# Softmax weights as the stationary operand, and a second norm taken by tokens

### What is the reference?

```python
scores = jnp.einsum('bqhrd,bkhd->bhrqk', q, k) * scale
scores = jnp.where(causal, scores, jnp.finfo(scores.dtype).min)
probs = jax.nn.softmax(scores, axis=-1)
y = jnp.einsum('bhrqk,bkhd->bqhrd', probs, v)
attn = y.reshape(Bq, Tq, N_HEADS * HEAD_DIM) @ wo
x = _layernorm(x + attn)
h = jax.nn.silu(_tlin(x, w1_w, w1_s)) * _tlin(x, w2_w, w2_s)
h = jax.nn.gelu(_tlin(h, h1_w, h1_s), approximate=False)
h = jax.nn.gelu(_tlin(h, h2_w, h2_s), approximate=False)
return _layernorm(x + _tlin(h, w3_w, w3_s))
```

### What was edited?

In the attention stage a 128x128 block of exponentials (keys by queries) becomes the stationary operand, and the values of those keys with a column of ones behind them, 33 columns, move; blocks above the diagonal are left out. The result has tokens on the partitions, 32 values and the sum beside each other for each head. VectorE takes the reciprocal of the sums and multiplies, four fp32 transposes per group of heads turn y back for the output projection, and ScalarE copies it out of PSUM. The logarithm and exponential that made the reciprocal before are gone, as are the key sums as separate products.

In the feed-forward stage the output scale is applied by VectorE together with the residual (`whole`), so the w3 weights stay exact and the last layer takes two products per block in place of three; the two centring products, the variance products and the two spreading products go. Four transposes bring tokens to the partitions, VectorE takes mean and variance by its batch-norm instructions, subtracts and scales, and four transposes turn the tile back (`turn`, `turn_back`). The order lists are new, and scores are looked ahead by five items in place of four.

```diff
+    LOOK = 5
+    order = (("mx", "v", "t", "nm", "mx", "te", "st", "vl", "mx", "st", "o", "mx", "oa", "q", "mx", "qh", "st", "mx",
+               "st", "rc", "ql", "pv", "mx", "st", "mx", "st", "k", "st", "mx", "kh", "pv", "x", "kl", "ya", "st",
+               "mx", "st", "mx", "sqr", "pv", "pv", "st", "st", "yb", "mx", "var", "rstd"),
+             ("mx", "st", "nm", "q", "mx", "st", "qh", "mx", "pv", "st", "norm", "mx", "st", "mx", "st", "t", "st",
+               "ql", "mx", "mx", "st", "k", "mx", "te", "kh", "st", "st", "mx", "kl", "pv", "ya", "mx", "mx", "pv",
+               "pv", "xr", "st", "yb", "mx", "st"))
...
-        bank_y, bank_den = bank_pv
+        sums_by_token = [bank[:, 0:2 * R * (L + 1)].rearrange("p (i h l) -> p i h l", i=2, h=R) for bank in bank_pv]
...
-            def key_sums(b, m):
+            def values(b, par, m):
 
                 g, j = groups[m]
                 wait(pe, s_diag, NP * b + m + 1)
                 if j == 0:
-                    wait(pe, s_den_ln, G * b + g)
-                for h in range(R):
-                    last = mm(bank_den[h * L:(h + 1) * L, j * P:T], ones[:], probs_of(j)[:, h, :],
-                              start=(j == 0), stop=(j == NI - 1))
-                last.then_inc(s_den, 1)
-
-            def values(b, par, m):
-
-                g, j = groups[m]
-                wait(pe, s_diag, NP * b + m + 1)
-                if j == 0:
-                    wait(pe, s_y, G * b + g)
-                for h in range(R):
-                    last = mm(bank_y[h * L:(h + 1) * L, j * P:T], vs[:, par, j, g, :], probs_of(j)[:, h, :],
-                              start=(j == 0), stop=(j == NI - 1))
+                    wait(pe, s_y, 2 * (G * b + g))
+                for i in range(j, NI):
+                    for h in range(R):
+                        last = mm(sums_by_token[i // 2][:, i % 2, h, :], probs_of(j)[:, h, (i - j) * P:(i - j + 1) * P],
+                                  vs[:, par, j, g, :], start=(j == 0 and i % 2 == 0 and h == 0), stop=(j == i),
+                                  skip_group_check=True)
                 last.then_inc(s_pv, 1)
+
+            def turn_y(b, g):
+
+                wait(pe, s_y, 2 * (G * b + g + 1))
+                wait(pe, *((s_ys, G * b + 1) if g else (s_lnv, b)))
+                for i in range(NI):
+                    last = nc.tensor.transpose(bank_b[:, i * P:(i + 1) * P], y_tok[:, i].rearrange("p h l -> p (h l)"),
+                                               unit[:])
+                last.then_inc(s_y_turned, 1)
...
-                wait(pe, s_y, G * (n + 1))
...
-            def layer_d(t, par):
-                wait(pe, f_y, t)
-                mm(bank_d[:], center[:], x_hi[:, par, :], start=True, stop=False)
-                mm(bank_d[:], center[:], x_lo[:, par, :], start=False, stop=False)
+            def layer_d(t):
+                wait(pe, f_whole, t)
                 for kc in range(FC):
                     wait(pe, f_cl, FC * t + kc + 1)
-                    last = three(bank_d[:], w3_hi[:, kc, :], w3_lo[:, kc, :], c_hi[kc], c_lo[kc],
-                                 start=False, stop=(kc == FC - 1))
+                    last = layer(bank_d[:], w3_hi[:, kc, :], w3_lo[:, kc, :], c_hi[kc], c_lo[kc],
+                                 start=(kc == 0), stop=(kc == FC - 1))
                 last.then_inc(f_d, 1)
 
-            def f_variance(t):
-
-                wait(pe, f_sq, t + 1)
-                wait(pe, f_r, t)
+            def turn(t):
+
+                wait(pe, f_whole, t + 1)
+                wait(pe, f_y, t)
                 if isinstance(t, int) and t == 0:
                     pe.wait_ge(s_lnv, NB)
                 for j in range(NI):
-                    last = mm(bank_v[:, j:j + 1], sq[:, j * P:(j + 1) * P], mean_of[:, 0:1], start=True, stop=True)
-                last.then_inc(f_var, 1)
-
-            def f_spread(t):
-
-                wait(pe, f_i, t + 1)
-                mm(bank_v[:], mean_exact[:], diag_hi[:], start=True, stop=False)
-                mm(bank_v[:], mean_exact[:], diag_lo[:], start=False, stop=True).then_inc(f_w, 1)
+                    last = nc.tensor.transpose(bank_v[:, j * P:(j + 1) * P], whole_f[:, j * P:(j + 1) * P], unit[:])
+                last.then_inc(f_turned, 1)
+
+            def turn_back(t):
+
+                wait(pe, f_scaled, t + 1)
+                for j in range(NI):
+                    last = nc.tensor.transpose(bank_v[:, j * P:(j + 1) * P], by_token[:, j * P:(j + 1) * P], unit[:])
+                last.then_inc(f_back, 1)
 
             def tile(t, par, before, left):
-                layer_b(t, 0)
+                for c in range(FC - 1):
+                    layer_b(t, c)
                 if two_before(t):
-                    f_spread(t - 2)
-                layer_b(t, 1)
-                layer_b(t, 2)
+                    turn_back(t - 2)
                 if before:
-                    layer_d(t - 1, 1 - par)
-                layer_b(t, 3)
+                    layer_d(t - 1)
+                layer_b(t, FC - 1)
                 if before:
-                    f_variance(t - 1)
+                    turn(t - 1)
...
-            def denominator_ln(b, g):
-                wait(act, s_den, NP * b + NI * (g + 1))
-                wait(act, s_y, G * b + g)
-                A(rden[:], bank_den[:], ACT.Ln).then_inc(s_den_ln, 1)
-
-            def denominator(b, g):
-                wait(act, s_den_ln, G * b + g + 1)
-                A(rden[:], rden[:], ACT.Exp, scale=-1.0).then_inc(s_rden, 1)
+            def y_evac(b, g):
+                wait(act, s_y_turned, G * b + g + 1)
+                wait(act, s_o, b)
+                A(ys[:, g, :], bank_b[:], ACT.Copy).then_inc(s_ys, 1)
...
-            def square(t):
-                wait(act, f_d, t + 1)
-                wait(act, f_var, t)
-                A(sq[:], bank_a[:], ACT.Square).then_inc(f_sq, 1)
-
-            def rstd_evac(t):
-                wait(act, f_w, t + 1)
-                A(rstd[:], bank_b[:], ACT.Copy).then_inc(f_r, 1)
+            def result(t, par):
+                wait(act, f_back, t + 1)
+                wait(act, f_store[par], 8 * (t - par) + 16)
+                A(y_out[par], bank_b[:], ACT.Copy).then_inc(f_y, 1)
...
-                if b == 0 and k == 6:
-
-                    for c in range(FC):
-                        prep(V.tensor_tensor(w3[:, c, :], w3[:, c, :], s3_row[:], ALU.mult))
-                if b == 0 and k == 7:
-                    prep(V.tensor_reduce(w3_mean[:], w3, AX_X, ALU.add))
-                    prep(V.tensor_scalar(w3_mean[:], w3_mean[:], 1.0 / P, None, ALU.mult))
-                if b == 0 and k == 8:
-                    for c in range(FC):
-                        prep(V.tensor_scalar(w3[:, c, :], w3[:, c, :], w3_mean[:, c:c + 1], None, ALU.subtract))
...
-            def normalise(b, g, par):
-                wait(dve, s_pv, NP * b + NI * (g + 1))
-                wait(dve, s_rden, G * b + g + 1)
-                wait(dve, s_o, b)
-                V.tensor_tensor(ys[:, g, :], bank_y[:], rden[:], ALU.mult).then_inc(s_y, 1)
+                    elif what in ("ya", "yb"):
+                        normalise(b, k, what == "yb")
+
+            def normalise(b, g, half):
+
+                wait(dve, s_pv, NP * b + NI * g + 2 * (half + 1))
+                tokens = slice(2 * half, 2 * half + 2)
+                V.reciprocal(rden[:, tokens, :], sums_by_token[half][:, :, :, L]).then_inc(s_rden, 1)
+                wait(dve, s_rden, 2 * (G * b + g) + half + 1)
+                wait(dve, s_y_turned, G * b + g)
+                V.tensor_tensor(y_tok[:, tokens], sums_by_token[half][:, :, :, 0:L],
+                                rden[:, tokens, :].unsqueeze(3).to_broadcast([P, 2, R, L]), ALU.mult).then_inc(s_y, 1)
...
+            def whole(t):
+                wait(dve, f_d, t + 1)
+                wait(dve, f_turned, t)
+                V.scalar_tensor_tensor(whole_f[:], bank_a[:], s3[:, 0:1], x1[:, bass.ds(value(t * T), T)], ALU.mult,
+                                       ALU.add).then_inc(f_whole, 1)
+
+            def token_moments(t):
+
+                wait(dve, f_turned, t + 1)
+                for j in range(NI):
+                    V.bn_stats(out=token_sums[:, j, :], in_=bank_b[:, j * P:(j + 1) * P]).then_inc(f_sums, 1)
+                wait(dve, f_sums, NI * (t + 1))
+                V.memset(gate[:, 2:3], 0.0)
+                for j in range(NI):
+                    V.bn_aggr(out=moments[:, j, :], in_=token_sums[:, j, :]).then_inc(f_moments, 1)
...
-            def on_diagonals(t):
+            def scale(t):
                 wait(dve, f_n, NEWTON_STEPS * (t + 1))
-                V.tensor_copy(y_hi[:], newton_y[:]).then_inc(f_yh, 1)
-                wait(dve, f_yh, 2 * t + 1)
-                V.tensor_tensor(y_lo[:], newton_y[:], y_hi[:].bitcast(F32), ALU.subtract).then_inc(f_yh, 1)
-                wait(dve, f_yh, 2 * t + 2)
```

(200 more changed lines are left out.)

4 lines of the change are left out of this document (removed), and 5 rows, old and new, of the table order.

### Where does the old version spend its time?

How to read it: one execution, slowest core, us unless ns; L and a number is a source line. 1 busy time by engine, 2 the same in 40 slices (tenths; PEclk the granted TensorE clock), 3 DMA queues, 4 the chain that set the end, 5 groups by cost and what they waited for, 6 DMA issues and landing times.

```text
span 927.5 us, 18018 instructions
## 1 busy us (share of the span) xinstructions
PE 876.2 (94%) x5186; PEld 591.8 (64%) x5186; DVE 652.9 (70%) x1825; ACT 565.6 (61%) x1005; POOL 289.7 (31%) x572
## 2 busy tenths in 40 slices
PE   5888899999999999999999689999999999999994
PEld 4545456656665656565654368777777777777773
DVE  3778987777777778777783356777777777777753
ACT  2134656676666666666766476666666666666662
POOL 1012323233242333333323323333333333333331
PEclk8579999999999999999999899999999999999998
DMA  5322423333232322323310000000000000000000
GB/s 161 81 75 60 107 67 74 79 69 75 74 83 67 90 61 67 90 67 83 69 48 14 1 1 1 12 12 11 11 11 11 11 11 11 11 11 11 12 12 23
DMA packets 30163, 42.89 MB, mean 46 GB/s; under 512 B 9648, under 2 KB 10800, under 8 KB 29872
## 3 DMA queue, kind: packets, MB, share of 16 engines
q1 hardware_dynamic: 28928, 42.05, 17.4%
q10 hardware_dynamic: 1200, 0.41, 0.2%
HBM read 12.54 MB, written 4.19 MB: 18 GB/s over the span
## 4 chain that ended last, share of the span: by engine, by line
PE 61%; issue 17%; POOL 11%; DVE 6%; ACT 3%; DMA 1%; POOLq 1%; SPq 1%; DVEq 0%; ACTq 0%
PE bank_max L569 10%; PE bank_s L601 8%; PE bank_pv L622 8%; PE bank_pv L611 7%; POOL qs L477 7%; PE bank_pv L691 5%; PE bank_pv L692 5%; PE bank_b L670 3%; POOL newton_t L473 3%; PE bank_a L502 2%; PE bank_a L504 2%; PE bank_a L503 2%; PE bank_max L573 2%; PE bank_a L528 1%; DVE mx L1044 1%
## 5 line engine op out<-in xcount | busy, mean ns | idle before, releaser
L836 ACT ACTIVATE probs<-bank_s 128x512 f32<-128x512 f32 (+1 forms) x352 | 183.5, 557 | 151.5 <-PE bank_s L601 148.8
L691 PE MATMUL bank_pv<-qs,h_hi 128*128 128x512 f32 x512 | 205.9, 402 | 3.0 <-POOL qs L477 2.1
L692 PE MATMUL bank_pv<-qs,h_hi 128*128 128x512 f32 x512 | 202.7, 396 | 0.0
L1048 DVE CUSTOM_DVE_ANT_0 bank_max<-bank_max,max_mask 128x384 f32<-128x384 f32 (+1 forms) x256 | 157.7, 637 | 49.1 <-issue 45.5
L569 PE MATMUL bank_max<-ks,qs 96*128 96x256 f32 (+2 forms) x512 | 158.3, 368 | 15.8 <-DVE mx L1044 6.6
L569 PEld LDWEIGHTS bank_max<-ks,qs 96*128 96x128 f32 x512 | 96.2, 200 | 75.1 <-DVE mx L1048 41.3
L601 PE MATMUL bank_s<-qs,ks 98*128 98x512 f32 (+1 forms) x352 | 140.6, 430 | 2.4 <-ACT probs L836 2.3
L909 ACT ACTIVATE tmp<-bank_pv,sh 128x512 f32<-128x512 f32 x128 | 88.1, 688 | 75.9 <-PE bank_pv L692 54.4
L440 POOL TENSOR_TENSOR gate<-mean_of 128x1 f32<-128x1 f32 x128 | 25.6, 200 | 339.8 <-ACT probs L836 339.8
L691 PEld LDWEIGHTS bank_pv<-qs,h_hi 128*128 128x128 f32 x512 | 96.6, 189 | 34.5 <-POOL qs L477 11.3
L692 PEld LDWEIGHTS bank_pv<-qs,h_hi 128*128 128x128 f32 x512 | 96.7, 189 | 21.8
(11 more groups left out here) (190 smaller groups left out, 1461.8 us busy)
## 6 DMA issues: line engine op xcount, KB each, us to landing
qs<-q_hi SPq DMA_DIRECT2D x252, 64.0 KB, 2.0
x_f<-xT_dram SPq DMA_DIRECT2D x32, 256.0 KB, 2.7
qs<-q_lo SPq DMA_DIRECT2D x128, 64.0 KB, 2.0
out_dram<-tmp SPq DMA_DIRECT2D x16, 256.0 KB, 2.0
qs<-nmT SPq DMA_DIRECT2D x64, 8.0 KB, 1.9
tmp<-h1T_dram SPq DMA_DIRECT2D x1, 1024.0 KB, 5.1
tmp<-h2T_dram SPq DMA_DIRECT2D x1, 1024.0 KB, 5.1
tmp<-wqT_dram SPq DMA_DIRECT2D x1, 512.0 KB, 3.4
```

What stands on the lines that cost most here:

```text
L691: mm(dst, w_hi, m_hi, start=start, stop=False)
L692: return mm(dst, w_hi, m_lo, start=False, stop=stop)
L836: A(probs_of(j)[:, h:h + n, :], bank_s[k % 2][:, 0:n * width_of[j]].rearrange("p (h t) -> p h t", h=n), ACT.Exp).then_inc(s_exp, 1)
L1048: V.tensor_tensor_reduce(scores, scores, max_mask[:, T - width:T], 1.0, LOWEST, ALU.add, ALU.max, mx[:, at:at + 1]).then_inc(s_mx, 1)
```

### How long did it take before?

| | |
|---|---|
| time, median of 3 runs | 933.26 us (928.91 to 933.76) |
| profiled execution: its own time, its span | 929.19 us, 927.5 us |
| mean granted TensorE clock | 0.966 |
| TensorE busy | 876.2 us (94%) |
| TensorE weight loads busy | 591.8 us (64%) |
| VectorE busy | 652.9 us (70%) |
| ScalarE busy | 565.6 us (61%) |
| GpSimd busy | 289.7 us (31%) |

### Faster or slower?

Slower: a run takes 33.8% more time than it did.

The kernel with the change takes 1249.1 us (median of 4 runs, 1242.4 to 1250.3) against 933.5 us: 1.338 times as long, 95% interval 1.331 to 1.344. TensorE is still the engine that sets the pace.

A forecast was written before the change was run, and what follows sets the result against it. The prediction took TensorE's own time per batch in attention as the bound. It summed +113 (products), +22 (turning y) and -20 us (feed-forward) to +115 us, and took 1045 us, range 1000 to 1095.

The forecast's parts named there:

- The step that failed: Attention stage: TensorE sets the pace, busy in 377.0 of 380 us at a granted clock of 1.00.
- The price of a pass: Attention's new fp32 products: the weight load costs, 0.105 us a pass; fewer columns won't help.
- +113 us for the products: Attention: 80 weight loads take 8.4 us per group of four heads, 3.5 us more, over 32 groups.
- +22 for turning y: Attention: four added transposes per group, estimated at 0.7 us, cost +22 us.
- -20 for the later layers: Feed-forward: a tile loses 1.9 us of products and 0.8 us of variance, gains about 1.4 us of transposes: -1.3 us.
- some idle time may be absorbed: TensorE: some of its idle may be absorbed, while new waits on the turned y may cost; no size given.
- The way named to the other side: Attention: short-column passes overlap weight loads at 0.055 us, new products 4.4 us a group, time near 895 us; chance of faster 0.07.

### Why was the prediction wrong?

**Main cause.** Most of the 316 us that the change lost were lost because its short products let TensorE's granted clock fall to the lower of its two levels (1.2 in place of 2.4 GHz) for much of the attention stage, while the engine was busy all the time. With only the moving values padded from 33 to 64 columns, and the same number of weight loads, the kernel took 1030.3 us in place of 1249.1, and the clock in attention went from 0.70 to 1.00. So 219 us of the loss go with the clock. Another 116 us are the rest of the new attention stage at nearly full clock, its weight loads above all (1030.3 against 914.4 us with the attention stage of before and the new later layers), and the new later layers give 19 us back (914.4 against 933.0 us, the kernel before as timed beside these): 219 + 116 - 19 = 316.

**The step that failed.** The prediction of 1045 us (1000 to 1095) took the granted clock of 1.00 that the attention stage had before and priced every pass at it. It read that TensorE was busy and would stay so, which held (200.0 us of 200), and left the clock at 1.00 without a reason of its own, which did not hold: after the change it was 0.70 in that stage. A busy engine is not always one at full clock. Before, the softmax products moved 128 to 512 columns behind each short load, in four strips of the array side by side; after, 33 columns follow a load of 128. In the trace the clock was 1.00 while score, maximum and projection products ran, it fell in a run of 32 passes (0.89 over that run), and 24 passes behind it went at 0.50. All 29 falls between 200 and 700 us came in a run of the new passes or at most 0.3 us behind its end. What fell with it was not only the new passes (0.207 us each in place of 0.110) but also every other product of the stage: a score product of 512 columns took 0.43 us where it takes 0.23. That is why the clock cost 219 us, about twice what the new attention stage costs more at nearly full clock (116).

The Trainium skill, "TensorE: Matmul & The Clock Gate", Part 1, says that a clock gate in front of the array knows two levels, 1.2 and 2.4 GHz, and sets them by how busy TensorE has been. The trace agrees with the two levels (0.50 and 1.00). It does not agree that busyness, read as the busy share of a profile, tells which of them is granted: at 0.50 TensorE was busy 4.97 of 4.97 us.

**The price of a pass was right.** The prediction argued from the value projection (eight fp32 passes of 64 columns in 0.84 us) and from the one-column variance products (0.94 us for eight) that the load sets the price, 0.105 us. At full clock the padded kernel shows 0.110 us (24 passes in 2.63 us), and a run of 32 in 3.52 us; with 33 columns, where a run happened to fall at full clock, 24 passes took 2.60 us, so the 31 added columns cost nearly nothing. The Trainium skill, "TensorE: Matmul & The Clock Gate", section "LDWEIGHTS (loading the stationary operand)", gives a load in ns as its columns divided by 1.2, which makes an estimate of 107 ns for 128; the trace agrees at full clock, and at the lower clock a pass took 0.207 us.

**The sum at full clock came near, with errors that cancel.** It said +113 us for the products, +22 for turning y and -20 for the later layers, +115 in all; the padded kernel, which has just these at nearly full clock, stands 97 us above the kernel before. A batch took 36.1 us there against 28.6 before, +7.5 us or 120 us over 16 batches. The transposes were put too high: 0.44 us for four, not 0.7, since each is a single pass. (The 0.7 does not follow from 0.105 us a pass either: four products of two passes would be 0.84.) In the chain of waits the new passes moved the end by 8.8 us a group of heads (4.9 with the old products), where 8.4 were forecast. Against that, the score and maximum products moved it by 10.3 us a batch where they had 11.6 before, some 21 us over 16 batches that the forecast did not have as a term; it only said that some idle time may be absorbed.

**The later layers, right in size and partly by luck.** The forecast was -1.3 us a tile, about -20 us in all; a tile measured 22.88 us against 23.82, -0.94 us or 15 us over 16 tiles, and the kernel with this half alone -19 us (no run shows where the other 4 us are won). The part removed is 2.7 us a tile (eight wide products of 0.23 us and the variance, 0.8), and eight single-pass transposes at 0.11 us add 0.9. So 1.8 us should have been won, and about half of it went into a wait that the prediction did not have, since it took VectorE's work to stay off the path: TensorE now waits before it turns a tile back, for the scaling by VectorE (L1230), which itself waits for Newton steps that GpSimd now does after its other work. In the trace's waits of TensorE, then of VectorE, between 900 and 1210 us:

```profile
PE bank_b L756 <- DVE sq L1230: 13.0, 13, 1.1
...
DVE sq L1230 <- POOL newton_y L478: 16.2, 13, 1.3
```

TensorE waited 13 times, 13.0 us in all, once per tile.

**The way named to the other side** (short passes overlapping their loads at 0.055 us, about 895 us) did not happen: in runs at full clock a pass cost 0.110 us.

**Is it the run length or the mix?** With the same passes issued four at a time between the wide products, the clock in attention was 0.81 and the time 1208 us; with half as many passes (fp32r, one pass each) the clock was 0.85 and the time 973 us. Breaking up the runs thus recovers little (41 us, new waits included), while fewer narrow passes recover much, and more columns behind each did too (219 us). The fp32r kernel changed the type of the products together with their number, and no run separates the two. What in the short products lowers the clock was not tried, and stays open.

### What carries over to other kernels?

When a change swaps which operand is stationary, count the columns that move behind each weight load, before and after, and look for products of that form in a trace together with the granted clock; a price read from a few such passes amid wide ones holds at full clock only. Price the whole stage at both clock levels, since a fall of the clock slows every product there and can cost more than the products that cause it. If short products can't be avoided, padding their columns may cost next to nothing and hold the clock, as 64 in place of 33 columns did here (219 us won), though the old form with four strips was still faster (914 us with the same later layers, against 1030).

### What did the runs show of the hardware?

A TensorE that is busy without a gap can be granted the lower clock: 0.50 over 4.97 us of 4.97 busy. More work made the kernel faster: 64 columns in place of 33 behind each of 2560 loads, 1030 us in place of 1249. An fp32 transpose of 128x128 is one pass (0.11 us at full clock), where the fp32 products of the value projection, the variance and the softmax are two. In attention the clock fell only in, or within 0.3 us behind, runs of the short products (29 of 29 falls between 200 and 700 us).
